# Graph attention in two layers: the denominators of all heads in one PSUM bank, the last tiles bank by bank, the sum over heads on VectorE

**Trace summary.** How to read it: one execution, slowest core, us unless ns; L and a number is a source line. 1 busy time by engine, 2 the same in 40 slices (tenths; PEclk the granted TensorE clock), 3 DMA queues, 4 the chain that set the end, 5 groups by cost and what they waited for, 6 DMA issues and landing times.

```text
span 609.8 us, 11631 instructions; the slowest of 8 cores (607.0 to 609.8 us)
## 1 busy us (share of the span) xinstructions
PE 578.2 (95%) x4557; PEld 198.3 (33%) x4557; DVE 568.9 (93%) x883; ACT 430.0 (71%) x944; POOL 3.7 (1%) x8
## 2 busy tenths in 40 slices
PE   2599999999999998989999799999999999999997
PEld 2424423223323222223332233333332333333235
DVE  5799787999998899999999999999899999999966
ACT  3879969978876659653769854974967769596612
POOL 0000000000000000000000000000000000000001
PEclk9789999999999999989999999999999999999999
DMA  8999999999999954000003000000000000000000
GB/s 232 277 335 340 332 328 341 339 335 343 335 339 334 323 156 139 2 1 2 1 2 123 18 1 2 1 1 2 3 1 1 2 1 1 2 1 2 3 1 11
DMA packets 11292, 76.37 MB, mean 125 GB/s; under 512 B 2073, under 2 KB 2073, under 8 KB 2658
## 3 DMA queue, kind: packets, MB, share of 16 engines
q1 hardware_dynamic: 11234, 75.59, 37.9%
HBM read 75.31 MB, written 0.28 MB: 124 GB/s over the span
## 4 chain that ended last, share of the span: by engine, by line
PE 70%; DVE 19%; DMA 4%; issue 4%; ACT 2%; POOL 0%; DVEq 0%; POOLq 0%; ACTq 0%
PE ps L1546 27%; PE ps L1345 15%; PE ps L1554 13%; DVE T L1010 8%; PE ps L1354 8%; DVE T0s L1010 3%; DMA raw<-in_adj 3%; DVE T L877 3%; DVE x_h L1010 2%; PE ps L1601 1%; DMA x_h<-in_x 1%; PE ps L1375 1%; PE ps L1215 1%; PE ps L1265 1%; ACT pos L382 1%
## 5 line engine op out<-in xcount | busy, mean ns | idle before, releaser
L1010 DVE SCALAR_TENSOR_TENSOR T<-R,th,M 128x512 f32<-128x512 f32 x272 | 183.3, 741 | 0.0
L877 DVE SCALAR_TENSOR_TENSOR T<-r,th,pos 128x1024 f32<-128x1024 f32 x128 | 158.1, 1276 | 13.1 <-PE ps L1354 6.8
L382 ACT ACTIVATE pos<-raw 128x2048 bf16<-128x2048 int32 x64 | 120.8, 1906 | 25.5 <-DMA raw<-in_adj 25.2
L632 ACT ACTIVATE Ws<-h,bt 128x64 f32<-128x64 f32 x512 | 128.9, 337 | 5.6 <-PE ps L1554 4.7
L1345 PE MATMUL ps<-T,wh 128*64 128x512 f32 x512 | 121.0, 608 | 5.7 <-DVE T L877 5.7
L1546 PE MATMUL ps<-T,Ws 128*32 128x512 f32 x1088 | 124.6, 598 | 0.7 <-DVE T L1010 0.7
L1010 DVE SCALAR_TENSOR_TENSOR T0s<-R,th,M 128x512 f32<-128x512 f32 x136 | 93.7, 742 | 0.1
L622 ACT ACTIVATE M<-Mt,onesF 128x512 bf16<-128x512 bf16 x64 | 46.2, 722 | 56.4 <-DVE T L1010 27.8
L1010 DVE SCALAR_TENSOR_TENSOR x_h<-R,th,M 128x512 f32<-128x512 f32 x104 | 70.1, 743 | 2.4 <-ACT M L622 2.4
L1554 PE MATMUL ps<-T,bt 128*32 128x512 f32 x544 | 65.2, 600 | 2.9 <-DVE T L1010 2.9
L1354 PE MATMUL ps<-T,d0e 128*32 128x512 f32 x512 | 64.3, 605 | 1.0 <-DVE T L877 1.0
(11 more groups left out here) (221 smaller groups left out, 338.7 us busy)
## 6 DMA issues: line engine op xcount, KB each, us to landing
raw<-in_adj SPq DMA_DIRECT2D x64, 1024.0 KB, 18.8
R<-row_scores SPq DMA_DIRECT2D x3, 2048.0 KB, 10.0
x_h<-in_x SPq DMA_DIRECT2D x2, 512.0 KB, 6.6
A0s<-in_qkv SPq DMA_DIRECT2D x1, 390.0 KB
bt<-in_a SPq DMA_DIRECT2D x1, 256.0 KB
row_scores<-sT SPq DMA_DIRECT2D x1, 144.0 KB
bt<-in_Pw SPq DMA_DIRECT2D x1, 128.0 KB
out<-res SPq DMA_DIRECT2D x1, 128.0 KB, 2.1
```

The lines of the kernel that those rows point to most:

```text
L382: nc.scalar.activation(pos[:, u // 2 % PN, :, u % 2 * CH:(u % 2 + 1) * CH], raw[:, u % RS, :, :], ACT.Relu)\
L632: w = nc.scalar.activation(Ws[:, u, h, :], h0[:, jt, :], ACT.Copy, scale=dd[:, jt, S * H + h:S * H + h + 1])
L877: nc.vector.scalar_tensor_tensor(out=T0[:, num % TS, :], in0=r0[:, p % 2, :], scalar=th0[:, jt:jt + 1], in1=pos[:, (p * NG1 + jt // UJ) % ...
L1010: p = nc.vector.scalar_tensor_tensor(out=T[u][:, h, :], in0=R[g % 2][:, h, :], scalar=th[:, jt, S * H + h:S * H + h + 1], in1=M[:, num % U ...
```

**Old kernel.**

| | before |
|---|---|
| time, median of 3 runs | 608.19 us (608.18 to 660.93) |
| the profiled execution | 611.6 us; its longest core 609.8 us |
| spans of the 8 cores | 607.0 to 609.8 us, granted clock 0.986 to 0.992 |
| TensorE busy | 578.2 us (95%) |
| VectorE busy | 568.9 us (93%) |
| ScalarE busy | 430.0 us (71%) |
| GpSimd busy | 3.7 us (1%) |
| chain that ended last | TensorE 70%, VectorE 19%, DMA 4%, issue 4%, ScalarE 2% |

**Computes.**

```python
def layer1(atom_embeddings, edges, Qw, Qb, Kw, Kb, Vw, Vb, a, Pw, Pb):   # 4096 nodes, 64 features, 8 heads
    Q = atom_embeddings @ Qw + Qb
    K = atom_embeddings @ Kw + Kb
    V = atom_embeddings @ Vw + Vb
    S1 = jnp.einsum('id,kdh->ikh', Q, A1)
    S2 = jnp.einsum('jd,kdh->jkh', K, A2)
    e = S1[rows[:, None], kidx] + S2[rows[None, :], kidx]
    valid = (edges >= 0)[..., None]
    e = jnp.where(valid, jax.nn.leaky_relu(e, negative_slope=NEG_SLOPE), 0.0)
    attn = jax.nn.softmax(e, axis=1)
    out = jnp.einsum('ijh,jhd->ihd', attn, Vh).reshape(n, h * d)
    return out @ Pw + Pb

h = jnp.maximum(_layernorm(x, axis=-1), 0.0)
x = x + layer0(h, adj, W, a)          # masked softmax over 4096 neighbours, one head, then elu
h = jnp.maximum(_layernorm(x, axis=-1), 0.0)
x = x + layer1(h, adj, ...)           # adj holds 0 and 1: two classes of edge
```

**Patch.** The denominators of the eight heads go into one bank in place of two. For this a table `dz` holds each factor with a zero beside it; the stationary operand is two columns of it, (factor, zero) for heads 0 to 3 and (zero, factor) for heads 4 to 7, so that two heads add up in two rows of the same 32 partitions. `dz` is zeroed by VectorE in the beginning and filled by ScalarE. Each segment now has five banks to copy out, and five turns of projection or transpose, where it had six. VectorE makes the last three tiles in plain order. TensorE does the denominators of tiles 29 and 30, then the values of heads 0 to 3 of these two tiles, the denominators of tile 31, and then closes the four banks of values one after the other. There is one chain of denominators and factors for all heads. The old sums of heads 0 to 4 are scaled and added up by VectorE, those of heads 5 to 7 are scaled by ScalarE and added up by TensorE; GpSimd has no part in it. The diff, cut to its core (`turn` keeps its meaning with a plain order of tiles; `by_head` only regroups an array by head):

```diff
@@ -64,11 +64,14 @@
 
     ROWS = (13, 8, 18)
     MERGE = 8
-    TURNS = (2, 5, 0, 1, 3, 4)
-    FIRST_TURNS, LATER_TURNS = (2, 3, 6, 8, 10, 12), (2, 3, 12, 15, 18, 21)
+    VALUE_BANK, DEN_BANK = (0, 1, 3, 4), 2
+    NB = 5
+    TURNS = (4, 0, 1, 2, 3)
+    FIRST_TURNS, LATER_TURNS = (2, 6, 8, 10, 12), (2, 12, 15, 18, 21)
+    HZ = 2 * H + 1
+    LAST, OLD_V = 3, 5
     LN0 = 4
     ACT_WH = 5
-    OLD_P = (4, 6)
     WH_BANK = (5, 6, 7, 4, 0, 1, 2, 3)
...
-            def program(kvals):
-                segs = segments(kvals)
-                pool.wait_ge(merged, 4 * (len(segs) - 2))
-                for Q, (h0, h1) in enumerate(((0, OLD_P[0]), OLD_P)):
-                    pool.wait_ge(fab_made, Q + 1)
-                    nc.gpsimd.tensor_tensor(
-                        O[:, :, h0:h1, :], O[:, :, h0:h1, :],
-                        fab[:, 0, :].rearrange("p (b h) -> p b h", h=H)[:, :, h0:h1].unsqueeze(3)
-                        .to_broadcast([P, IB, h1 - h0, F]), ALU.mult).then_inc(old_p, 1)
-            both_paths(pool, program)
...
+                        if dst is dd:
+                            tiles = places[0][0]
+                            act.wait_ge(dz_zero, 1)
+                            nc.scalar.activation(dz[:, 0, tiles, 1:HZ:2], bt[:, tiles, 0:H], ACT.Exp, scale=scale)\
+                                .then_inc(dz_made, 1)
+                            act.wait_ge(dz_made, 1 if tiles.start == 0 else 2)
                         for tiles, cols in places:
                             nc.scalar.activation(dst[:, tiles, cols], bt[:, tiles, cols], ACT.Exp, scale=scale)\
                                 .then_inc(tab_exp, 1)
+
+                def dz_copy(S):
+
+                    if S == 1:
+                        act.wait_ge(tab_exp, 6)
+                    else:
+                        act.wait_ge(pe_quad, (S - 1) * NT * NQ)
+                    nc.scalar.activation(dz[:, S % 2, :, 1:HZ:2], dd[:, :, S * H:(S + 1) * H], ACT.Copy).then_inc(dz_made, 1)
...
                 def evacuate(g, b):
-                    if g == last_seg and b % 3 == 2:
-                        act.wait_ge(den_done, b // 3 + 1)
+
+                    if b == NB - 1:
+                        act.wait_ge(den_done, g + 1)
                     elif g == last_seg:
-                        act.wait_ge(pe_quad, (n * NT - US) * NQ + b // 3 + 1)
+                        act.wait_ge(bank_done, b + 1)
                     else:
-                        act.wait_ge(pe_quad, (segs[g][0] * NT + segs[g][2] - 1) * NQ + b // 3 + 1)
+                        act.wait_ge(pe_quad, turn(segs[g][0] * NT + segs[g][2] - 1, b // 2))
                     if g > 0:
-                        act.wait_ge(acc_tr, g * 6)
-                    nc.scalar.activation(accS[:, b, :], ps[:, b, :], ACT.Copy).then_inc(acc_ev, 1)
+                        act.wait_ge(acc_tr, g * NB)
+                    nc.scalar.activation(accS[:, b, :], ps[:, (*VALUE_BANK, DEN_BANK)[b], :], ACT.Copy).then_inc(acc_ev, 1)
...
                         if g > 1 and MERGE + 3 <= at < MERGE + 3 + H:
                             old_sums(g - 1, at - MERGE - 3)
+                        if jt == 26 and S + 1 < n:
+                            dz_copy(S + 1)
...
-                for Q in range(NQ):
-                    for b in (2, 0, 1):
-                        evacuate(last_seg, 3 * Q + b)
-                    factors(last_seg + Q, Q)
-
-                act.wait_ge(fab_made, 2)
+                def old_scaled_by_head(h):
+
+                    for b in range(IB):
+                        w = nc.scalar.activation(O[:, b, h, :], O[:, b, h, :], ACT.Copy,
+                                                 scale=fab[:, 0, b * H + h:b * H + h + 1])
+                    w.then_inc(old_s, 1)
+
+                evacuate(last_seg, NB - 1)
+                evacuate(last_seg, 0)
+                evacuate(last_seg, 1)
+                factors(last_seg)
+                act.wait_ge(fab_made, 1)
                 act.wait_ge(merged, 4 * (last_seg - 1))
-                for h in range(OLD_P[1], H):
-                    for b in range(IB):
-                        nc.scalar.activation(O[:, b, h, :], O[:, b, h, :], ACT.Copy,
-                                             scale=fab[:, 0, b * H + h:b * H + h + 1]).then_inc(old_s, 1)
+                evacuate(last_seg, 2)
+                old_scaled_by_head(OLD_V)
+                old_scaled_by_head(OLD_V + 1)
+                evacuate(last_seg, 3)
+                old_scaled_by_head(OLD_V + 2)
             both_paths(act, program)
...
+            nc.vector.memset(dz[:, :, :, :], 0.0).then_inc(dz_zero, 1)
...
-                for Q in range(NQ):
-                    for jt in range(NT - US, NT):
-                        probs(last_seg, jt, range(4 * Q, 4 * Q + 4))
-
-                for Q in range(NQ):
...
-                    dve.wait_ge(den_tr, Q + 1)
-                    link(nc.vector.tensor_copy(denTQ, ps[:, (6, 1)[Q], :].rearrange("p (b h r) -> p b h r", b=IB, r=32)[:, :, :, 0]))
-                    dve.sem_inc(den_got, 1)
-                    link(nc.vector.tensor_scalar(pres, denTQ, 0.0, None, ALU.is_gt))
...
-                    nc.vector.tensor_tensor(arg1, Lp, t1, ALU.subtract).then_inc(ab_arg, 1)
-                    dve.wait_ge(ab_done, last_seg + Q)
-                    link.mark(nc.vector.tensor_tensor(denQ, denQ, ab0, ALU.mult))
...
-                    nc.vector.tensor_tensor(fab0, ab0, rdenQ, ALU.mult).then_inc(fab_made, 1)
-                    link(nc.vector.tensor_tensor(fab1, ab1, rdenQ, ALU.mult))
-                    for m in (2 * Q, 2 * Q + 1):
-                        h = 2 * m
-                        dve.wait_ge(proj_ps, m + 1)
-                        link.mark(nc.vector.tensor_tensor(
-                            accT[:, :, h:h + 2, :],
-                            ps[:, (2, 7, 5, 6)[m], :].rearrange("p (b h f) -> p b h f", b=IB, f=F),
-                            wide(fab[:, 1, :])[:, :, h:h + 2, :], ALU.mult))
-                    link.after_all()
-                    link(nc.vector.tensor_tensor(accT[:, :, 4 * Q:4 * Q + 2, :], accT[:, :, 4 * Q:4 * Q + 2, :],
-                                                 accT[:, :, 4 * Q + 2:4 * Q + 4, :], ALU.add))
-                    link(nc.vector.tensor_tensor(accT[:, :, 4 * Q, :], accT[:, :, 4 * Q, :], accT[:, :, 4 * Q + 1, :], ALU.add))
-                    link(nc.vector.tensor_tensor(res[:, :, :], accT[:, :, 4 * Q, :], (x1, res)[Q][:, :, :], ALU.add))
+                pres, t1, t2, Lp = (by_head(tiny[:, m, :]) for m in range(4))
+                arg0, arg1 = (by_head(abarg[:, m, :]) for m in range(2))
+                ab0, ab1 = (by_head(ab[:, m, :]) for m in range(2))
+                fab0, fab1 = (by_head(fab[:, m, :]) for m in range(2))
...
+                dve.wait_ge(den_tr, 1)
+                link(nc.vector.tensor_copy(denT[:, :].rearrange("p (b q r) -> p b r q", q=NQ, r=4),
+                                           ps[:, 6, :].rearrange("p (b r s) -> p b r s", b=IB, s=32)[:, :, :, 0:NQ]))
+                link(nc.vector.tensor_scalar(pres, denTA, 0.0, None, ALU.is_gt))
...
+                nc.vector.tensor_tensor(arg1, Lp, t1, ALU.subtract).then_inc(ab_arg, 1)
+                dve.wait_ge(ab_done, last_seg)
...
+                link(nc.vector.reciprocal(rdenA, denA))
+                nc.vector.tensor_tensor(fab0, ab0, rdenA, ALU.mult).then_inc(fab_made, 1)
+                link(nc.vector.tensor_tensor(fab1, ab1, rdenA, ALU.mult))
+
+                def projected(v):
+
+                    h = 2 * v
+                    dve.wait_ge(proj_ps, v + 1)
+                    link(nc.vector.tensor_tensor(
+                        accT[:, :, h:h + 2, :], ps[:, (5, 7, 6, 5)[v], :].rearrange("p (b h f) -> p b h f", b=IB, f=F),
+                        fab1[:, :, h:h + 2].unsqueeze(3).to_broadcast([P, IB, 2, F]), ALU.mult))
+                    if v == 0:
+                        dve.sem_inc(first_read, 1)
+
+                def folded(to, h):
+
+                    return nc.vector.tensor_tensor(accT[:, :, to, :], accT[:, :, to, :], accT[:, :, h, :], ALU.add)
+
+                def onto_first(a):
+
+                    return nc.vector.tensor_tensor(O[:, :, 0, :], O[:, :, 0, :], a, ALU.add)
+
+                link(nc.vector.tensor_tensor(O[:, :, 0:OLD_V, :], O[:, :, 0:OLD_V, :],
+                                             fab0[:, :, 0:OLD_V].unsqueeze(3).to_broadcast([P, IB, OLD_V, F]), ALU.mult))
+                link(nc.vector.tensor_tensor(O[:, :, 0:2, :], O[:, :, 0:2, :], O[:, :, 2:4, :], ALU.add))
+                link(onto_first(O[:, :, 1, :]))
+                link(onto_first(O[:, :, 4, :]))
+                projected(0)
+                projected(1)
+                link(nc.vector.tensor_tensor(accT[:, :, 0:2, :], accT[:, :, 0:2, :], accT[:, :, 2:4, :], ALU.add))
+                link(folded(0, 1))
+                link(onto_first(accT[:, :, 0, :]))
+                projected(2)
```

(176 more changed lines are left out.)

80 lines of the change are left out of this document (27 added, 53 removed).

**Predicted.** VectorE's unchanged tile pace was to bound layer 1, ending near 588.3 us; TensorE's last product near 601.3 us plus 3.7 us ended arithmetic near 605.0 us, 2 us under 607.1 us. Forecast 606.2 us, range 604.4 to 608.6 us.

**After the run.** New time over old: 0.9958, so close to no change.

| | before | after |
|---|---|---|
| time, median | 608.85 us | 606.07 us |
| ratio after / before | | 0.9958, 95% interval 0.9945 to 0.9971 |
| profiled execution: time, span of its slowest core | 611.6, 609.8 us | 605.25, 601.8 us |
| TensorE, VectorE, ScalarE, GpSimd busy | 578.2, 568.9, 430.0, 3.7 us | 572.5, 571.0, 428.9, 0.7 us |

The account below looks back on a forecast made before the run.

Parts of the forecast that it names:

- the place of the gain: End of the kernel: arithmetic was to end near 605.0 us, 2 us less than 607.1 us.
- What stands behind TensorE's last product: End: copy 0.6 us, projection about 1.2, multiplication 0.65, two additions of 0.42, with gaps 3.7 us.
- The time up to that product: End: from 588.3 us nine groups (7.8 us), a transpose and three projections; last product near 601.3 us.
- the gaps where TensorE alternates: End, between products: transpose about 1.1 us, three projections about 4.0 us, gaps included.
- VectorE's factors and sums: End: near 594.4 to 602.8 us, claimed to stay just ahead.
- One transpose less in the inner segments buys little: Second class, two inner segments: 0.66 us plus gap each; VectorE still ends its last tile near 588.3 us.
- That GpSimd and TensorE's additions could go without a price: End: the forecast names no separate price for dropping GpSimd's part or TensorE's additions.
- The order of the end: End: denominators, factors, projections and sums no longer all follow the last product; 7.2 us behind it becomes 3.7 us.
- The width of the stationary operand: Denominator matmuls: narrower ones stream the same 512 columns, four at a time, so no gain was given.

Follow-up runs that it names:

- the second set of executions of the changed one: The changed kernel run once more, unchanged, beside the kernel before: 606.06 us against 608.18 us, ratio 0.9963 (0.9949 to 0.9976).

**Why the time was right, and which of its steps were not.**

The forecast was 606.2 us, from 608.2 us; measured were 606.07 us, a ratio of 0.9958. The direction and the place of the gain, the end of the kernel, were right. That the total fits within 0.2 us is in part luck: the end gave 1.0 us and layer 1 0.6 us more than forecast, and 1.6 us outside the span, which nobody forecast, took that back.

**The main cause of the outcome** is the end of the kernel, after VectorE's last tile: 21.5 to 21.6 us before, 18.5 us after, some 3.1 us less, each the same within 0.1 us in two executions. After TensorE's last product only a copy, one projection, one multiplication and two additions are left, 3.7 us, where there had been denominators, factors, projections and sums, 7.2 us. Layer 1 gives 0.6 us more. Against this stand 1.6 us outside the span of the slowest core (from its first to its last instruction). Beside one another on one chip, the slowest span fell by 3.7 us, the distance from it to the time grew from 1.8 to 3.45 us, and the time fell by about 2 us.

**What stands behind TensorE's last product** was right: summed as 3.7 us, measured as 3.7 us (595.13 to 598.84 us).

**The time up to that product** was mis-sized. The forecast had TensorE's last product 13.0 us after VectorE's last tile; it came 12.1 us after. The term at fault is the gaps where TensorE alternates: one transpose and three projections between the products were put at 5.1 us and took 4.0 us (0.7 for the transpose, 2.1 for the pair of projections, 1.2 for the single one, each from the end of one issue of products, taken as start + 0.86 us for each bank turn, to the start of the next). So the end gave 3.1 us where the forecast had 2.1 us. One consequence: VectorE's factors and sums, forecast to stay just ahead of the last projection, ended 0.3 us behind it.

**"One transpose less in the inner segments buys little"** was the weak step. It argued that VectorE sets the pace inside layer 1, since it makes its tiles at the same pace in both kernels, and then let TensorE go on from VectorE's last tile without a lag. VectorE's pace was right. But over the last 230 us before that tile TensorE waited for nothing, and it was the one behind; that it had no lag in the changed kernel was due to the spared turn itself. With two banks for the denominators put back into the changed kernel, TensorE began the last denominators 0.76 us later against VectorE's last tile, the end grew by 1.5 us to 20.0 us, layer 1 grew by 0.6 us on cores with an undisturbed clock, and the ratio to the kernel before was 1.0008: no gain in time left, though the end was still 1.6 us shorter than before. The turn spared in the last segment comes back where TensorE's lag is paid, at the end. At the change of class VectorE waited 0.9 us for the mask and now waits 0.3 us; the mask stands behind TensorE's last products of the class and ScalarE's copies, and whether the spared turn or the spared copy gave it was not separated.

**That GpSimd and TensorE's additions could go without a price** was assumed, not priced. Scaled by GpSimd and added by TensorE again, the old sums cost 2.5 us of the end (21.0 against 18.5 us). The cost was not GpSimd, which was ready 4 us early, but five additions of about 0.48 us on TensorE ahead of the last projection. Yet the time rose by less: ratio 0.9991 (0.9976 to 1.0005) against 0.9963 (0.9949 to 0.9976) for the changed kernel, some 1.7 us, in sets of their own, since the distance from span to time is 1.8 us there and 3.45 us in the changed kernel.

**That distance** from the slowest core's span to the time nobody foresaw, and its cause stays open. It was 1.8 us in the kernel before and in the one with the old sums back on GpSimd and TensorE, and 3.3 to 4.3 us in every execution of all the others. A GpSimd program that only waits, and one with a single 128x1 multiplication late in the kernel, both left it at 3.5 us. So neither the program nor one late computation on GpSimd explains it. Whether a larger GpSimd computation, or another part of that variant, does was not tried.

**The order of the end** did what the forecast said of it. With the denominators of the last three tiles moved behind all values the time was 625.24 us, a ratio of 1.0213: the end grew by 14.9 us. About 11 us of it are factors and sums that stand bare behind the last product, and some 4 us are TensorE's waits for tiles that VectorE had not made, which the early denominators otherwise fill. With only the last two banks of values closed together the end grew by 1.0 us to 19.5 us. These prices, with one part taken back at a time (1.5, 2.5, 1.0 and 14.9 us), do not add up to 3.1 us and need not: VectorE's sums end within 0.3 us of TensorE's last projection, so a delay to either is paid in full.

**The layer 0 stage** fell by 2.1 us in the first pair of profiles. Nearly all of that was not the change's: run side by side, the spans of the two kernels leave 0.4 us for all that lies ahead of layer 1, and the layer 0 stage moves by 4 us from core to core within one execution.

**What to carry to other kernels.**

When two engines are both busy throughout, find out which is behind: look up where each last waited for the other, and by how much one lags in using what the other made; work spared on that one is paid out at the end, even if it was spared far from it. At the end of a kernel, put first what has the longest chain behind it, close the accumulators one by one, and count the additions that stand ahead of the last projection. And do not take a difference of two spans for a difference in time: compare the time less the slowest span in both kernels, and run both once more before a stage is credited to the change.

**What the runs showed of the hardware.**

The width of the stationary operand did not matter to a matmul of 512 columns: 592 ns in the mean with 128x2 and 600 ns with 128x32, four at a time in both. The time of an execution less the span of its slowest core is steady for a kernel (1.75 to 1.92 us over all executions of the kernel before) but not the same for all kernels (3.42 to 3.76 us in the second set of executions of the changed one); what sets it was not found. A short fall of the granted clock cost time in layer 1 only where TensorE had no wait left to absorb it. VectorE's wait for the mask at the change of class comes in two sizes 1.6 us apart: 0.9 or about 2.4 us with six banks, 0.3 or about 1.9 us with five. The longer one stands on exactly the 17 of 80 profiled cores whose granted clock fell between 340 and 355 us, by 1.7 us of full speed on the core looked at (0.83 for 10 us). A fall near 270 us (on core 5 of the kernel before 0.66 in the 5 us from 270 us) left the wait at 0.9 us; TensorE still waited for VectorE and ScalarE after it.
